# Sums, turns and low halves moved, TensorE's pair loop written out, value weights read in place: a two-layer cross-attention kernel on one core

**Profile.** One profiled execution on the slowest core, in us unless ns is written; L12 is line 12 of the kernel. 1 busy time (PEld: TensorE's weight loads), 2 busy tenths in 40 slices (PEclk: granted clock), 3 DMA queues, 4 the chain that ended last, 5 costly groups with the idle time before them and its releaser, 6 DMA issues.

```text
span 626.5 us, 18043 instructions
## 1 busy us (share of the span) xinstructions
PE 597.2 (95%) x6877; PEld 459.3 (73%) x6877; DVE 437.9 (70%) x666; ACT 319.5 (51%) x481; POOL 332.4 (53%) x405
## 2 busy tenths in 40 slices
PE   5999999999999999999999999999999999999997
PEld 3767767779767767779777777776896776777786
DVE  6667777754777777764776777777367777777373
ACT  2655555640656555551465555555255565565242
POOL 6246665684266665584123566667534566665420
PEclk9999999999999999999999999999999999999999
DMA  5013433251003422351001243334300242223201
GB/s 185 17 29 97 121 100 91 77 149 30 17 24 97 124 77 68 79 158 34 1 1 35 56 126 96 100 86 123 87 18 18 53 118 67 71 76 88 69 1 35
DMA packets 67160, 45.41 MB, mean 72 GB/s; under 512 B 7408, under 2 KB 63728, under 8 KB 67120
## 3 DMA queue, kind: packets, MB, share of 16 engines
q1 hardware_dynamic: 65856, 44.07, 25.4%
q10 hardware_dynamic: 1184, 0.41, 0.2%
q0 software_dynamic: 80, 0.39, 0.2%
HBM read 10.76 MB, written 0.52 MB: 18 GB/s over the span
## 4 chain that ended last, share of the span: by engine, by line
PE 91%; DVE 3%; ACT 2%; issue 2%; DMA 1%; ACTq 0%
PE pv L612 18%; PE score_t L569 16%; PE score_t L485 12%; PE score L684 10%; PE score L554 7%; PE score_t L598 6%; PE score_t L490 5%; PE score_t L588 5%; PE proj L485 5%; PE proj L490 2%; PE score_t L579 1%; PE score L485 1%; DVE neg_wide L1077 1%; PE proj L812 1%; PE pv L812 1%
## 5 line engine op out<-in xcount | busy, mean ns | idle before, releaser
L422 POOL TENSOR_TENSOR key_sum<-probs_t 128x512 f32<-128x512 f32 x128 | 162.8, 1283 | 139.2 <-ACT probs_t L881 139.2
L1077 DVE TENSOR_REDUCE neg_wide<-score 128x4 fp32r<-128x1024 f32 x128 | 156.1, 1220 | 67.5 <-PE score L554 67.5
L881 ACT ACTIVATE probs_t<-score_t 128x1024 f32<-128x1024 f32 x128 | 125.8, 1024 | 59.2 <-PE score_t L588 59.2
L1085 DVE RECIPROCAL inv_rows<-score_t 128x256 f32<-128x256 f32 x64 | 112.4, 1757 | 39.6 <-PE score_t L598 39.2
L612 PE MATMUL pv<-probs_t,v_pair 128*32 128x256 f32 x2048 | 122.3, 379 | 0.0
L892 ACT ACTIVATE heads_t<-pv 128x512 f32 (+1 forms) x64 | 38.2, 597 | 135.8 <-PE pv L612 135.8
L432 POOL TENSOR_TENSOR heads_t<-heads_t,inv_wide 128x512 f32 (+1 forms) x64 | 82.0, 1281 | 22.4 <-ACT heads_t L892 15.1
L612 PEld LDWEIGHTS pv<-probs_t,v_pair 128*32 128x32 f32 x2048 | 64.9, 110 | 33.4
L569 PE MATMUL score_t<-q_hi,k_lo 64*128 64x256 f32 x512 | 80.9, 303 | 7.6 <-ACT max_rows L886 3.4
L569 PE MATMUL score_t<-q_hi,k_hi 64*128 64x256 f32 x512 | 75.0, 279 | 0.0
L569 PE MATMUL score_t<-q_lo,k_hi 64*128 64x256 f32 x512 | 74.8, 278 | 0.0
(11 more groups left out here) (124 smaller groups left out, 916.4 us busy)
## 6 DMA issues: line engine op xcount, KB each, us to landing
v_pair<-v_sb SPq DMA_DIRECT2D x64, 256.0 KB, 2.7
inv_wide<-inv_rows SPq DMA_DIRECT2D x256, 64.0 KB, 2.0
wq_raw<-in_wq_dram SPq DMA_DIRECT2D x8, 256.0 KB, 3.6
wo_sb<-in_wo_dram SPq DMA_DIRECT2D x32, 64.0 KB, 2.0
wv_raw<-in_wv_self_dram SPq DMA_DIRECT2D x4, 256.0 KB, 4.0
wk_raw<-in_wk_self_dram SPq DMA_DIRECT2D x4, 256.0 KB, 4.9
w_up_raw<-in_w_up_dram SPq DMA_DIRECT2D x4, 256.0 KB, 3.2
wv_raw<-in_wv_cross_dram SPq DMA_DIRECT2D x4, 192.0 KB, 2.6
```

Of the source, the lines that this page charges most:

```text
L422: pool.tensor_tensor(key_sum[:, b], p[:, :, 0, :], p[:, :, 1, :], ALU.add).then_inc(key_summed, 1)
L881: nc.scalar.activation(probs_t[:, b].rearrange("p h k q -> p (h k q)"), score_t[:, (b % 2) * 1024:(b % 2 + 1) * 1024], ACT.Exp).then_inc(e ...
L1077: nc.vector.tensor_reduce(to, score[:].rearrange("p (h s k) -> p h s k", h=2, k=seq), AX.X, ALU.max, negate=True).then_inc(maxed, 1)
L1085: nc.vector.reciprocal(inv_rows[:, c, :], score_t_bank[0][:, 0:2 * P]).then_inc(inverted, 1)
```

**Starting point.**

- time, median of 3 runs: 628.33 us (628.31 to 629.21)
- the profiled execution's own time: 628.27 us
- its span, first to last instruction: 626.5 us
- TensorE busy, products: 597.2 us (95%), 6877 products
- TensorE busy, weight loads: 459.3 us (73%)
- VectorE busy: 437.9 us (70%)
- ScalarE busy: 319.5 us (51%)
- GpSimd busy: 332.4 us (53%)
- chain that ended last: PE 91%, DVE 3%, ACT 2%, issue 2%, DMA 1%
- largest parts of it: pv 18%, score_t L569 16%, score_t L485 12%
- value copies, SP: 64 issues of 256 KB, 2.7 us to landing
- granted TensorE clock: 0.999

**Reference program.**

```python
h = layernorm(x);  x = attention(h, h) + x          # self, 16 heads of 64
h = layernorm(x);  x = attention(h, context) + x    # cross
h = layernorm(x);  a, gate = split(h @ w_up + b_up)
x = (a * gelu(gate)) @ w_down + b_down + x          # hidden width 512
# attention: softmax(q k^T / 8) v per head, then the output projection wo and its bias
```

**Patch.** The change moves several steps and writes out one loop; the arithmetic stays.

- **Sums.** `sum_keys` writes score_t bank 2 (proj in the last pair) where it wrote bank 0, and `invert` reads there. The wait on `inverted` moves from ahead of the first `score_keys` of a visit to ahead of the second.
- **Turned maxima.** In the loop they go to bank 0 where they went to bank 3, in the opening visits to pv. The turn of the opening visit stands ahead of its keys instead of behind. In the late visit the wait for the turned maxima stands behind the keys, ahead of the shift.
- **Query before key.** `which_of` gives the query first everywhere but for pair 0; the wait on the exponential stands between the two projections. TensorE waits for the weights of both at once.
- **Low halves.** VectorE makes both low halves of a visit ahead of the reciprocal, where the reciprocal stood between them; `score_keys` waits for both.
- **Loop.** TensorE's `Fori` over pairs 1 to 6 becomes a Python loop, so its instructions stand in the program once a pair. The other engines keep their loops.
- **Values.** `weigh` takes its weights from v_sb; v_pair, its transfers and their waits go.
- **Start.** GpSimd's subtraction for the first part of wv's low half waits until four tiles of the first normalised rows are out.
- **MLP.** The first gate product goes to proj instead of a score bank; the wait on the residual moves to the third gate product.

```diff
-        def which_of(j):
-            return 1 - j % 2
+        def which_of(j, first=False):
+            return 1 - j % 2 if first else j % 2
...
+        def gate_bank(j):
+            return proj_bank if j == 0 else score_bank[(j + 1 - j // hidden_tiles) % 2]
...
-            def copy_half(n, i, c):
-                sp.wait_ge(pv_made, visit_n(n, c) if i > 0 else visit_n(n, 0) + 1)
...
-                sp.dma_start(v_pair[:, at, :], v_sb[:, at, i * P:(i + 1) * P]).then_inc(v_pair_copied[c], 16)
...
                 pool.tensor_copy(hi, raw).then_inc(link[0], 1)
                 pool.wait_ge(*link)
+                if behind is not None:
+                    pool.wait_ge(behind, tiles_half)
                 pool.tensor_tensor(lo, raw, hi.bitcast(F32), ALU.subtract).then_inc(done, 1)
...
-                split_wv(0, "self", part)
+                split_wv(0, "self", part, xn_ready if part == 0 else None)
...
-                    pe.wait_ge(pair_split, n * 2 + (1 + j + 1))
+                    pe.wait_ge(pair_split, n * 2 + (1 + j + 1 if first else 3))
...
-            def sum_keys(n, c):
+            def sum_keys(n, c, to=score_t_bank[2]):
...
-                pe.wait_ge(v_pair_copied[c], (n + 1) * 16)
+                i = n % pairs
...
-                            at = 64 * hh + 32 * dims
+                            at = i * P + 64 * hh + 32 * dims
...
-                                                 v_pair[:, b * seq_tiles + kt, at:at + 32],
+                                                 v_sb[:, b * seq_tiles + kt, at:at + 32],
...
-                if values is None:
-                    pe.wait_ge(inverted, visit_n(n, c) - 1)
                 if not (opening or closing):
-                    pe.wait_ge(rows_out, visit_n(n, c) + 1)
-                    pe.wait_ge(qk_lo_out, proj_n(n, 2 * c + 3))
+                    if not late:
+                        pe.wait_ge(rows_out, visit_n(n, c) + 1)
+                    pe.wait_ge(qk_lo_out, proj_n(n, 2 * c + 4))
                 else:
                     pe.wait_ge(qk_lo_out, proj_n(n, 2 * c + 2))
                 if opening:
+                    pe.wait_ge(qk_lo_out, proj_n(n, 4))
+                    turn_maxima(n, c, pv_bank)
                     for j in (v_chunks - 4, v_chunks - 3):
                         pe.wait_ge(*v_out_by(values, j))
                 score_keys(n, 2 * c)
                 if opening:
-                    for j in (v_chunks - 2, v_chunks - 1):
-                        pe.wait_ge(*v_out_by(values, j))
-                    turn_maxima(n, c, 2)
                     score_rows(*after)
-                if opening or closing:
+                if opening or late or closing:
                     pe.wait_ge(rows_out, visit_n(n, c) + 1)
                 shift(n, 2 * c)
                 if late:
                     score_rows(*after)
                 if not opening:
                     pe.wait_ge(exped, step_n(n, 2 * c))
+                if values is None:
+                    pe.wait_ge(inverted, visit_n(n, c) - 1)
+                if opening:
+                    for j in (v_chunks - 2, v_chunks - 1):
+                        pe.wait_ge(*v_out_by(values, j))
                 score_keys(n, 2 * c + 1)
...
             def project_visit(kind, n, c):
+                project_qk(kind, n + 1, 2 * c)
                 pe.wait_ge(exped, step_n(n, 2 * c) + 1)
-                project_qk(kind, n + 1, 2 * c)
                 project_qk(kind, n + 1, 2 * c + 1)
-            def weigh_visit(n, c, first=False):
-                pe.wait_ge(exped, step_n(n, 2 * c + 3))
-                sum_keys(n, c)
+            def weigh_visit(n, c, first=False, closing=False):
+                if closing:
+                    if c == 0:
+                        pe.wait_ge(inverted, visit_n(n, c))
+                    sum_keys(n, c, proj_bank)
+                else:
+                    pe.wait_ge(exped, step_n(n, 2 * c + 4))
+                    sum_keys(n, c)
...
-                pe.wait_ge(exped, step_n(n, 2 * c + 1) + 1)
-                turn_maxima(*((n, 1) if c == 0 else (n + 1, 0)), 3)
+                turn_maxima(*((n, 1) if c == 0 else (n + 1, 0)),
+                            pv_bank if values is not None and c == 0 else score_t_bank[0])
...
-                pe.sem_inc(pe_held, 1)
-                with pe.Fori(1, pairs - 1) as i:
+                for i in range(1, pairs - 1):
                     for c in range(halves):
                         visit(kind, pair_n(L, kind, i), c)
...
-                    to = score_bank[(j + 1 - c) % 2] if which == 1 else up_bank[j % 4]
+                    to = gate_bank(j) if which == 1 else up_bank[j % 4]
...
                     elif j == 0:
+                        pass
+                    elif j == 2:
                         pe.wait_ge(residual_done, L * (3 * halves) + halves + 2)
...
                 if projects:
                     qk_low(n + 1, 2 * c)
+                    qk_low(n + 1, 2 * c + 1)
                 if weighed:
-                    invert(*((n, 0) if c == 1 else (n - 1, 1)), reused=not first)
-                if projects:
-                    qk_low(n + 1, 2 * c + 1)
+                    invert(*((n, 0) if c == 1 else (n - 1, 1)), reused=not first,
+                           sums=score_t_bank[2] if projects else proj_bank)
```

More of the change, by code:

```diff
@@ L98, in transformer_kernel @@
         v_sb = sb("v_sb", [P, tiles, inner])
-        v_pair = sb("v_pair", [P, tiles, P])
         ident_r = sb("ident_r", [P, P], F32R)
@@ L368, in _, with split, split_wv @@
                            ).then_inc(rows_loaded, 16)
-            def split(hi, lo, raw, link, done):
+            def split(hi, lo, raw, link, done, behind=None):
                 pool.tensor_copy(hi, raw).then_inc(link[0], 1)
                 pool.wait_ge(*link)
+                if behind is not None:
+                    pool.wait_ge(behind, tiles_half)
                 pool.tensor_tensor(lo, raw, hi.bitcast(F32), ALU.subtract).then_inc(done, 1)
-            def split_wv(L, kind, part):
+            def split_wv(L, kind, part, behind=None):
                 k_rows = P if kind == "self" else ctx_width
@@ L383, in split_wv @@
                 split(wv_hi[0:k_rows, at], wv_lo[0:k_rows, at], wv_raw[0:k_rows, at],
-                      (wv_link, n * 2 + part + 1), wv_split)
+                      (wv_link, n * 2 + part + 1), wv_split, behind)
             def split_up(L):
@@ L527, in project_qk @@
             def project_qk(kind, n, j, first=False):
-                which, c = which_of(j), j // 2
+                which, c = which_of(j, first), j // 2
                 k_rows, s_hi, s_lo = (P, h_hi, h_lo) if which == 0 or kind == "self" else (ctx_width, ctx_hi, ctx_lo)
                 if j < 2:
-                    pe.wait_ge(pair_split, n * 2 + (1 + j + 1))
+                    pe.wait_ge(pair_split, n * 2 + (1 + j + 1 if first else 3))
                 if not first:
@@ L597, in sum_keys @@
                         s, hh = j // 2, j % 2
-                        m = nc.tensor.matmul(score_t_bank[0][32 * j:32 * (j + 1), r * P:(r + 1) * P], ones[:],
+                        m = nc.tensor.matmul(to[32 * j:32 * (j + 1), r * P:(r + 1) * P], ones[:],
                                              key_sum[:, 2 * c + r, hh, s * P:(s + 1) * P],
@@ L749, in attention @@
                 score_visit(last, 0, (last, 2))
-                weigh_visit(last - 1, 1)
+                weigh_visit(last - 1, 1, closing=True)
                 pe.wait_ge(exped, step_n(last, 2))
-                turn_maxima(last, 1, 3)
+                turn_maxima(last, 1, score_t_bank[3])
                 score_visit(last, 1, None)
-                weigh_visit(last, 0)
+                weigh_visit(last, 0, closing=True)
                 pe.wait_ge(wo_loaded, (n + 1) * 128)
@@ L867, in v_out, with qk_high @@
                     nc.scalar.activation(v_part(j), v_bank(j), ACT.Copy).then_inc(v_out_act, 1)
-            def qk_high(n, j, banks=qk_bank):
-                which, c = which_of(j), j // 2
+            def qk_high(n, j, first=False):
+                which, c = which_of(j, first), j // 2
                 act.wait_ge(qk_made, proj_n(n, j) + 2)
-                nc.scalar.activation(qk_hi[which][:, half_cols(c)], banks[which], ACT.Copy,
+                nc.scalar.activation(qk_hi[which][:, half_cols(c)],
+                                     (qk_bank_first if first else qk_bank)[which], ACT.Copy,
                                      scale=(scale, 1.0)[which]).then_inc(qk_hi_out, 1)
@@ L937, in attention @@
                 n = pair_n(L, kind, 0)
[L938 removed]
+                maxima_out(n, 0, pv_bank)
                 visit(n, 0, 0, True, True, False)
@@ L971, in _ @@
                     at = L * n_cols + (B_UP + hidden_tiles + f)
-                    nc.scalar.activation(gate[:, j % 4, :], score_bank[(j + 1 - c) % 2], ACT.Gelu,
+                    nc.scalar.activation(gate[:, j % 4, :], gate_bank(j), ACT.Gelu,
```

(10 more changed lines are left out.)

60 lines of the change are left out of this document (24 added, 36 removed).

**Estimate beforehand.** TensorE, busy 597.2 of 626.5 us, was taken as the bound, with gains from its waits and late products. Terms 18.2 + 2.9 - 1.9 + 0 + 1.0 + 0.6 = 20.8 us off 628.27 gave 607.5, range 601 to 617.

**Outcome.** Change in run time: -4.0%.

The changed kernel takes 603.15 us (median of 4 runs, 602.70 to 603.54) against 628.36 for the kernel before, a ratio of 0.9596 with a 95% interval of 0.9579 to 0.9612. The forecast was 607.5, the range 601 to 617. Its profiled execution took 603.22 us, with a span of 601.4.

The account below looks back on a forecast made before the run.

Parts of the forecast that it names:

- First scores to shift: Loop visits: the stretch from first score products to first shift falls from 1.30 and 1.40 to 1.06, 0.58 us a pass.
- Query before key: Loop, half 0: the projection's 0.21 us wait on the exponential goes, less 0.03 for the turned maxima.
- Value copies: 64 transfers to v_pair and their waits go; nobody waited for them, so 0 us.
- VectorE's line: Loop: VectorE needs about 6.4 us a visit against TensorE's 6.63, a margin of 0.2 us.
- Rival (c): VectorE's line becomes the bound through a later reciprocal: 612 to 620 us, chance 0.07.
- Last pairs: Last pair of each attention: waits on reciprocal and exponential go, 0.72 x 4 = 2.9 us gained.
- First pairs: First pair of each attention: second visit loses 1.9 us in all, opening visit 0 (-1.4 to +0.8).
- MLP: First gate product no longer waits for the residual: 0.5 x 2 layers = 1.0 us gained.
- Start: First normalised rows end earlier with GpSimd's subtraction held behind them: 0.6 us gained, ends 0 and 2.7.
- rival (a): The written-out loop must be fetched, 30 more packets and 0.50 MB: 642 us, slower, chance 0.05.
- (b): Only the named waits go and the stretch to the shift keeps 1.3 to 1.4 us: about 622 us, chance 0.08.
- (d): Nothing happens, the waits only move to the next semaphore: 627 to 629 us, chance 0.03.

Follow-up runs that it names:

- x3_copies: The changed kernel with the value copies to v_pair and their waits put back: 606.92 us.
- x8_gate: The changed kernel with the MLP's first gate product back in the score bank and the residual's wait back ahead of it: 603.57 us.
- x6_no_hold: The changed kernel with GpSimd's first subtraction of wv's low half no longer held behind the normalised rows: 604.96 us.
- x1: The kernel before with only TensorE's loop over pairs 1 to 6 written out: 615.32 us.
- x9: The kernel before with TensorE's loop over pairs 1 to 6 cut into six loops of one pass: 615.32 us.
- x10: The kernel before with TensorE's loop over pairs 1 to 6 cut into three loops of two passes: 628.89 us.
- x4: The changed kernel with the wait on the reciprocal put back ahead of the first key products of a visit: 632.71 us.
- x2: The changed kernel with TensorE's loop kept as a loop and the value copies and their waits back: 607.08 us.

**Why the prediction came out right, and which of its steps missed.**

The sign, the place and the range held, and 607.5 lies 4.35 us above what was measured. Step by step:

- **First scores to shift, 0.58 us a pass.** Right in what changed, in both halves: 1.06 forecast, 1.05 and 1.06 measured, 0.59 a pass. The prediction bound banks, order and constants into one sum and could so not see that constants alone bring the stretch to 1.15, and that then the wait for the reciprocal is still met, only cheaply.
- **Query before key, 0.18 a pass.** Mis-sized: the loop gained 0.875 a pass, 0.59 of it in the stretch, so about 0.28 here. The wait's 0.21 was not all of its price: in half 0 the projection moved from 0.62 to 0.33 us behind the second score products, 0.29, as the two overlap again. What undoing the order costs, 1.6 us or 0.07 a pass, is less again, as a wait met with a constant is cheap.
- **Value copies, 0.** The reason for this term failed. "Nobody waited for them" was true of the trace of before only. With the moves TensorE arrives earlier while SyncE's queue keeps its order, and kept copies would have cost 3.8 us (x3_copies). But the other terms were all worked out with no copy late, so this one is not what the sum lacks, and that 607.5 stands beside the 606.92 of x3_copies is chance. By the stages above, the sum fell 4.3 us short by 2.8 in the loops (21.0 for 18.2), 0.7 in the last pairs, 0.6 at the start, 0.35 at the last output, which had no term, and 0.2 in the first pairs, less 0.3 in the MLP.
- **VectorE's line, margin 0.2 us.** It held: a visit takes 6.57 us, forecast 6.63, and no product of the loop waits for a reduction. Rival (c) did not come, but not by much: the load for the turned maxima waits for the second reduction 52 times (8.8 us in all, 0.2 at most), just short of holding the product.
- **Last pairs, 2.9.** Right in kind, 3.6 measured. With copies, 3.4 of these 3.6 would have been lost again at the same place.
- **First pairs.** The second visit's 3.1 us from projection to keys came as 3.16, a loss of about 0.5 each as forecast. The opening, put at 0 with ends -1.4 and +0.8, gives the rest of the 1.7: about +0.3 in a self attention and -0.2 in a cross attention, where the turn ahead of the keys stands 0.6 us for the reduction (the row of L568 above).
- **MLP, 1.0.** The low product of the first group starts 0.5 us earlier, as forecast, but by the end of the MLP 0.38 and 0.36 are left, and the same 0.36 and 0.38 separate x8_gate's trace from the changed kernel's (0.4 in all by the medians). A product may be released half a microsecond early and the stage still end by something else.
- **Start, 0.6 (0 to 2.7).** Mis-sized: 1.2 in the traces, where the first moments begin 0.32 us later in the run of after (4.50 for 4.18); 1.45 between the traces of x6_no_hold and x8_gate, where they begin together (second transposes at 19.65 and 18.20); 1.8 by the medians. The row that I leaned on, h_lo at 15.53, moved with the rest to 13.89. By the Trainium skill (SBUF — State Buffer, "SBUF: two separate sides") the steps of the root would stand for a whole instruction of GpSimd, and the trace agrees: 1.13 us for one step, ending with the subtraction. It is the longest of several (two other steps took 0.46 for 0.17 and 0.34 for 0.16 us), and the gain of the rows outweighs them: with 1.45 to 1.8 us the hold lies above the lower half of 0 to 2.7, where the prediction had put it.
- **Instruction fetch, rival (a).** Its quantities came as worked out (30 packets and 0.50 MB forecast, 29 and 0.47 measured), its price did not: TensorE is busy for 78.81 of 78.81 us in a written-out loop. That agrees with the rule of the Trainium skill (Runtime: NRT & Kernel Launch, "Instruction fetch mechanics") that the next block comes while the current one runs.
- **Rivals (b) and (d)** fall with the stretch and the sum. The 0.32 us that the prediction "can't see", and put beside the loop's registers with no more than a suspicion, are shown by x1, x9 and x10 to come with the counted values.

**What to carry to other kernels.**

A wait that is listed with a few tenths of a microsecond, met in every pass of a loop, is worth two looks: can it be moved to where it is already over, and how many instructions stand between the wait that ends last and the product. Either repair shortens the stall, and they don't add up: with the copies kept, 13.0 us and 21.3 us alone, 21.4 together. A transfer that nobody waits for today is free only at today's speed: ask, when TensorE gets faster, what its queue holds ahead of it.

**What the runs showed of the hardware.**

- From the end of the reciprocal to the load of weights that waits for it, 0.07 us passed with constants (all 56 visits of x1, x4 and x9), 0.22 to 0.37 with counted values, where one or two more instructions stood between (the 48 loop visits of the kernel before and of x10). Where the wait was over already, the register instructions cost nothing that could be measured (x2 against x3).
- Cutting the written-out passes into 24 loops of one pass changed nothing: 615.32 and 615.32 us.
- 7380 more instructions in the program cost no visible time: no idle TensorE in the changed kernel's loop, with twice the packets in the instruction queue.
